# Relative-position attention: the join's moving operand stored in a row, turned by the copy ahead of it

## Chip, cores and metric

One Trainium2 chip, one of its cores. The time is device microseconds of the whole kernel on that core, from a median of three runs; the profile is of one more execution, with its own time.

## What is computed

Sixteen sequences of 1024 tokens with 256 features go through one transformer layer: layer norm with a modulation, attention with 16 heads of 16 features and learned tables for relative positions, clipped at 32 to either side, then a second norm and a feed-forward block for half of the tokens. The change touches the part of the attention that adds the values' table:

```python
rel_idx = jnp.clip(pos[None, :] - pos[:, None], -MAX_REL, MAX_REL) + MAX_REL   # MAX_REL = 32
rel_k = rel_k_emb[rel_idx]
rel_v = rel_v_emb[rel_idx]
scores = jnp.einsum('bihd,bjhd->bhij', Q, K) * inv_sqrt_dk
scores = scores + jnp.einsum('bihd,ijd->bhij', Q, rel_k) * inv_sqrt_dk
attn = jax.nn.softmax(scores, axis=-1)
ctx = jnp.einsum('bhij,bjhd->bihd', attn, V)
ctx = ctx + jnp.einsum('bhij,ijd->bihd', attn, rel_v)
```

## The kernel before

The kernel has three stages one after another: projections for all sequences, attention, and output projection with the feed-forward block. The attention stage (`attend`) runs over 64 groups, each of one sequence and four heads (`HB = 4`). All engines run the same list of steps, one step a group, and tell each other by semaphores what is ready.

In a step TensorE goes through 64 tiles `t`. For each it makes one tile of scores with keys on the partitions (`score_cols`, 128 keys by 512 queries, L942) for this group, and one tile with queries on the partitions (`score_rows`, L928) for the next group, from which VectorE takes row maxima (`tile_max`, L1145). VectorE adds the keys' table to the near part of the first kind (L1182), and ScalarE takes the exponential (L1110). After each fourth tile the products with the values are added to `ctxT`, two banks of PSUM (`values`, L953): the four heads write to partitions 0, 32, 64 and 96 on, 17 rows each (16 features and the row sum). GpSimd copies the near part of the exponentials into `dt` (L1226).

At the end of a step `relative_values` (L968, L971, L973) multiplies these near parts with the values' table. A query is written as i x 128 + 32 q + a, with i the block (`NB = 8`), q the quarter of a block and a the offset in it (0 to 31). The products stand in two banks (`RELV_BANK` and the next), the first for a below 16, the second for the rest. A bank's 512 columns are ordered a, head, i; its partitions 32 q to 32 q + 15 hold the 16 features of quarter q.

ScalarE copies the two banks to SBUF (L1128), into `relvs`, a view of the tile `ctxs`. The first copy can run while TensorE is at the second half. Then, in the next step behind its fourth tile (`JOIN_AT = 3`), TensorE adds `relvs` to the context (`join`, L993): for each quarter, each bank of `ctxT` and each head one matmul with 16 columns of the identity as the weights and 128 columns of `relvs` as the moving operand, 32 in all. Operands are fp32, and the profile has two records for each such matmul. The output goes to partitions 32 h to 32 h + 15, columns i x 128 + 32 q + a: four runs of 32. Behind the join ScalarE copies the whole context out of PSUM (`context_out`, L1092), SyncE fetches the row sums out of it by DMA (L845), VectorE inverts them at `t = 10` (L1164), and after two more DMAs GpSimd scales the context (L1238) and SyncE writes it to memory.

SyncE's queue holds, in this order within a step: the maxima's rows (L810), the loads of queries, values and keys for later groups (L680, L681, L804, L687), and then the row sums' DMA of the group before.

In every second step TensorE also builds tables for the keys' part (`table`, L901), which ScalarE copies to `dt` (`table_out`, L1075): it reads a bank ordered x, head, i in the order head, i, x, with 8 values of x.

Of the kernel before, what the change touches and what calls it, by code (L numbers as in the profile page):

```python
# [27 lines left out]
ACT = mybir.ActivationFunctionType  # L28
# [5 lines left out]
R = 32  # L34
NR = 2 * R + 1
KT = D // P
NB = S // P
HB = 4
# [713 lines left out]
def attend(nc, dr, w, ngroups=B * NG):  # L752


    with ExitStack() as ctx:
        def sb(name, shape, dt=F32):
            return ctx.enter_context(nc.sbuf_tensor(name, shape, dt))

        def sem(name):
            return ctx.enter_context(nc.semaphore(name))  # L760
# [10 lines left out]
        m1 = sb("m1", [HB * NB // 2, PAIR], BF16)  # L771
        m2 = sb("m2", [HB * NB // 2, PAIR], BF16)
        ctxs = sb("ctxs", [P, S])
        relvs = ctxs[:].rearrange("p (a h i) -> p a h i", h=HB, i=NB)
        rs = sb("rs", [P, HB * S // P])
        pp = ctx.enter_context(nc.psum_tensor("pp", [P, 8 * CH], F32))
        bank = lambda n: pp[:, n * CH:(n + 1) * CH]
        ctxT = pp[:, 0:2 * CH]
        MAX_BANKS, ST_BANKS, RELV_BANK, SPARE = (2, 3, 7), (6, 4, 5), 4, 7
# [18 lines left out]
        dve_step, pool_step, act_step = sem("dve_step3"), sem("pool_step3"), sem("act_step3")  # L798
# [13 lines left out]
        def run_steps(eng, step):  # L812


            step(0, 0, True, 4)
            n = (ngroups - 5) // 12 * 12
            if n:
                with eng.Fori(0, n // 12) as turn:
                    for k in range(1, 13):
                        step(turn * 12 + k, k % 12, False, 4)  # L820
            for g in range(n + 1, ngroups):
                step(g, g % 12, False, min(4, ngroups - 1 - g))

        def with_tables(i, left):
            return i % UNIT == 0 and left > UNIT
# [57 lines left out]
        def _(pe):  # L883
# [101 lines left out]
            def join():  # L985

                pe.wait_ge(relvs_ok, 1)
                pe.sem_inc(relvs_ok, -1)
                for q in range(4):
                    for c in range(NC):  # L990
                        for h in range(HB):
                            to = ctxT[32 * h:32 * h + DK, c * CH:(c + 1) * CH].rearrange("p (i a) -> p i a", a=P)
                            mm = pe.matmul(to[:, :, R * q:R * q + R], w["ident"][:, 32 * q:32 * q + DK],  # L993
                                           relvs[:, :, h, c * NB // 2:(c + 1) * NB // 2].rearrange("p a i -> p i a"),
                                           start=False, stop=True, skip_group_check=True)
                mm.then_inc(ctx_full, 1)

# [61 lines left out]

            run_steps(pe, step)  # L1060
            join()

        @blk.scalar
        def _(act):
            def table_out(f, b4, banks=(SPARE,)):
                act.wait_ge(d_full, f + 1)
                x0 = f * XF
                j0 = 1 if x0 < R else 0  # L1070
                j1 = NB - 1 if x0 >= R + P else NB
                i0 = 1 if x0 >= R + P else 0
                src = bank(banks[f % len(banks)]).rearrange("p (x h i) -> p h i x", h=UNIT * HB, i=NB)
                to = dt[:, b4:b4 + UNIT].rearrange("p s h j x -> p (s h) j x")
                act.activation(to[:, :, j0:j1, x0:x0 + XF], src[:, :, i0:i0 + j1 - j0, :], ACT.Copy).then_inc(dt_ok, 1)  # L1075
                if f == DF - 1:
                    act.sem_inc(d_full, -DF)

            def ring_free(q):
                act.wait_ge(pv_ok, q + 1)  # L1080
                if WIN[q]:
                    act.wait_ge(win_ok, sum(WIN[:q + 1]))

            for f in range(DF):
                table_out(f, 0, EARLY_BANKS)

            def context_out():
                act.wait_ge(ctx_full, 1)
                act.sem_inc(ctx_full, -1)
                act.wait_ge(ctxs_free, 1)  # L1090
                act.sem_inc(ctxs_free, -1)
                act.activation(ctxs[:], ctxT, ACT.Copy).then_inc(act_step, 1)  # L1092
                act.wait_ge(act_step, 1)
                act.sem_inc(act_step, -1)
                act.sem_inc(ctx_pe, 1)
                act.sem_inc(ctx_sp, 1)

            def step(g, i, first, left):
                n_win = n_plain = 0
                for t in range(NT):  # L1100
                    q = t // HB
                    if t % HB == 0 and q >= RING:
                        ring_free(q - RING)
                    if WIN[q]:
                        n_win += 1
                        act.wait_ge(added, n_win)
                    else:
                        n_plain += 1
                        act.wait_ge(st_plain, n_plain)
                    act.activation(prob[:, q % RING * HB + t % HB], bank(ST_BANKS[t % 3]), ACT.Exp,  # L1110
                                   scale=SCALE).then_inc(exp_ok, 1)
                    if t in TABLE_AT and with_tables(i, left):
                        table_out(TABLE_AT[t], (i + UNIT) % Q_BUFS)
                    if t == JOIN_AT and not first:
                        context_out()
                act.sem_inc(added, -n_win)
                act.sem_inc(st_plain, -n_plain)
                act.wait_ge(win_ok, NWIN)
                act.wait_ge(pv_ok, NQ)
                act.sem_inc(win_ok, -NWIN)  # L1120
                act.sem_inc(pv_ok, -NQ)
                if left >= 2:
                    act.sem_inc(bufs_free, 1)
                half = R // 2
                act.wait_ge(ctxs_free, 1)
                for k in range(2):
                    act.wait_ge(relv_full, k + 1)
                    act.activation(relvs[:, k * half:(k + 1) * half].rearrange("p a h i -> p (a h i)"),  # L1128
                                   bank(RELV_BANK + k), ACT.Copy).then_inc(act_step, 1)
                    act.wait_ge(act_step, k + 1)  # L1130
                    act.sem_inc(relv_free, 1)
                act.sem_inc(relvs_ok, 1)
                act.sem_inc(relv_full, -2)
                act.sem_inc(act_step, -2)

            run_steps(act, step)
            context_out()

# [626 lines left out]
def build(nc, io, out, nbatch=B):  # L1765

    dr = scratch(nc)
    with ExitStack() as ctx:
        ident = ctx.enter_context(nc.sbuf_tensor("ident", [P, P], F32))
        with ExitStack() as c1:  # L1770
            def sb(name, shape, dt=F32):
                return c1.enter_context(nc.sbuf_tensor(name, shape, dt))
            w = dict(ident=ident, mhalf=sb("mhalf", [P, NB]), rk_bc=sb("rk_bc", [P, 2, DK]), 
                     rk_col=sb("rk_col", [P, 1]), wqT=sb("wqT", [P, KT, D]), wkT=sb("wkT", [P, KT, D]),
                     wvT=sb("wvT", [P, KT, D]), wcT=sb("wcT", [P, KT, H]))
            setup_project(nc, io, dr, w)
            project(nc, io, dr, w, nbatch)
        with ExitStack() as c2:
            def sb(name, shape, dt=F32):
                return c2.enter_context(nc.sbuf_tensor(name, shape, dt))  # L1780
            w = dict(ident=ident, identb=sb("identb", [P, P], BF16), qpk=sb("qpk", [C_ROWS, Q_BUFS, HB * S], BF16),
                     kpk=sb("kpk", [C_ROWS, K_BUFS, HB * S], BF16), rkp=sb("rkp", [ROWS, TA + TB], BF16),
                     rvt=sb("rvt", [P, XW, DK]), rvb=sb("rvb", [P, 2, DK]),
                     q_in=[c2.enter_context(nc.semaphore(f"q_in{i}")) for i in range(Q_BUFS)],
                     k_in=[c2.enter_context(nc.semaphore(f"k_in{i}")) for i in range(K_BUFS)])
            setup_attend(nc, io, dr, w)
            attend(nc, dr, w, nbatch * NG)
        with ExitStack() as c3:
            def sb(name, shape, dt=F32):
                return c3.enter_context(nc.sbuf_tensor(name, shape, dt))  # L1790
            w = dict(ident=ident, mhalf2=sb("mhalf2", [P, NB]), before=sb("before", [P, P]), woT=sb("woT", [P, KT, D]),
                     w1=sb("w1", [P, KT, F]), w2=sb("w2", [P, FT, D]), b1c=sb("b1c", [P, FT]),
                     bias=sb("bias", [3, 2, 2, D], BF16), ones3=sb("ones3", [3, P], BF16), wr_bc=sb("wr_bc", [P, D]))
            setup_ffn(nc, io, w)
            ffn(nc, io, dr, out, w, nbatch)
# [23 lines left out]
```

## Time and profile before

| | us |
|---|---|
| median of three runs | 6292.54 |
| lowest, highest | 6285.91, 6294.28 |
| profiled execution | 6314.37 |
| its span | 6312.6 |

| engine | busy us | share of the span |
|---|---|---|
| PE (TensorE) | 5825.6 | 92% |
| DVE (VectorE) | 4298.5 | 68% |
| ACT (ScalarE) | 3310.2 | 52% |
| POOL (GpSimd) | 1270.5 | 20% |

Busy shares are averages over the three stages. The attention stage lies between some 600 and 5450 us. In rows of the trace, PE is a matmul and PEld the load of its weights; `idle before <-X` is how long the engine did nothing ahead of the group of instructions, and what it waited for; a q behind an engine's name is its sequencer, "issue" is a wait for nothing that the profile shows. Matmuls overlap, so the sum of their means is more than the time they take.

### The profile page before, as it was taken

To read this page: it belongs to the slowest core of one execution; us is meant where nothing else is said; L and a number is where in the kernel's file an instruction comes from. 1 tells how busy PE (TensorE), PEld (TensorE's weight loads), DVE (VectorE), ACT (ScalarE), POOL (GpSimd) and SP (SyncE) were. 2 spreads that over 40 slices of the span, in tenths; PEclk is the share of its full clock that TensorE was granted. 3 is DMA by queue.
4 is the path that set the end of the run, shared out by engine and by line. 5 is a ranking of instruction groups with operands and counts; after the bars stand their busy time and mean duration, and the time that the engine had idled before them with its cause. 6 is when DMAs were issued, how large, how long until landed. Compare 5 with 4: busy or idle time off the path is not lost. (4 is left out here: it accounts for less than half of the span.)

```text
span 6312.6 us, 164034 instructions
## 1 busy us (share of the span) xinstructions
PE 5825.6 (92%) x67980; PEld 3195.9 (51%) x67980; DVE 4298.5 (68%) x9391; ACT 3310.2 (52%) x5811; POOL 1270.5 (20%) x1297
## 2 busy tenths in 40 slices
PE   5887999999999999999999999999999999578987
PEld 2444455555455555555555555555555555355554
DVE  4765766676676766666776767766676677278885
ACT  2553555565565666555665655655565565222221
POOL 2443111111111111111111111111111111033343
PEclk8997999999999999999999999999999999899998
DMA  3445122222222222222222222222222221234443
GB/s 119 176 175 145 19 38 41 42 40 36 37 36 38 36 36 36 37 41 40 40 40 37 36 38 36 36 40 42 39 40 36 36 38 21 67 111 124 137 137 93
DMA packets 283112, 377.95 MB, mean 60 GB/s; under 512 B 131102, under 2 KB 218368, under 8 KB 269572
## 3 DMA queue, kind: packets, MB, share of 16 engines
q1 hardware_dynamic: 270084, 342.40, 25.1%
q0 software_dynamic: 12288, 25.21, 1.6%
q8 instruction: 521, 8.54, 0.6%
q14 instruction: 219, 1.79, 0.1%
HBM read 244.04 MB, written 129.62 MB: 59 GB/s over the span
## 5 line engine op out<-in xcount | busy, mean ns | idle before, releaser
L1145 DVE TENSOR_REDUCE tmax<-pp 128x1 f32<-128x512 f32 x4096 | 2748.6, 685 | 624.5 <-PE pp L928 586.8
L1110 ACT ACTIVATE prob<-pp 128x512 f32<-128x512 f32 x4096 | 2373.1, 598 | 1096.8 <-DVE pp L1182 685.1
L942 PE MATMUL pp<-qpk,kpk 98*128 98x512 bf16 (+5 forms) x6656 | 1647.8, 310 | 46.1 <-ACT prob L1110 22.3
L928 PE MATMUL pp<-kpk,qpk 96*128 96x512 bf16 (+7 forms) x5632 | 1588.9, 327 | 6.0 <-PEq L908 1.4
L1182 DVE TENSOR_TENSOR pp<-pp,dt 128x160 f32<-128x160 f32 (+2 forms) x2560 | 796.4, 312 | 675.0 <-PE pp L942 659.6
L1226 POOL COPY dt<-prob 128x768 f32<-128x768 f32 (+2 forms) x640 | 434.5, 679 | 4030.3 <-PE pp L953 4030.3
L953 PE MATMUL pp<-prob,vs 128*17 128x512 f32 (+3 forms) x11264 | 1081.2, 484 | 0.2 <-PEq L1047 0.2
L942 PEld LDWEIGHTS pp<-qpk,kpk 98*128 98x128 bf16 (+1 forms) x6656 | 552.5, 100 | 863.3 <-ACT prob L1110 577.0
L928 PE MATMUL pp<-identb,dt 128*32 128x32 bf16 (+1 forms) x5632 | 803.9, 202 | 4.1 <-issue 4.1
L928 PEld LDWEIGHTS pp<-identb,dt 128*32 128x32 bf16 (+1 forms) x5632 | 445.8, 95 | 693.7 <-issue 554.5
L928 PEld LDWEIGHTS pp<-kpk,qpk 96*128 96x128 bf16 (+1 forms) x5632 | 550.1, 100 | 267.8 <-DVE tmax L1145 62.0
L968 PE MATMUL pp<-dt,rvt 128*16 128x32 f32 x16384 | 525.5, 244 | 56.9 <-issue 56.1
L968 PEld LDWEIGHTS pp<-dt,rvt 128*16 128x16 f32 x16384 | 493.2, 107 | 120.0 <-issue 119.7
L971 PE MATMUL pp<-dt,rvt 128*16 128x28 f32 x4096 | 511.4, 244 | 18.1 <-issue 18.1
L973 PE MATMUL pp<-dt,rvt 128*16 128x28 f32 x4096 | 509.1, 243 | 10.7 <-issue 10.6
L901 PE MATMUL pp<-qpk,rkp 96*128 96x64 bf16 x6144 | 474.1, 233 | 33.5 <-PEq L891 33.5
L1075 ACT ACTIVATE dt<-pp 128x512 f32<-128x512 f32 (+1 forms) x768 | 440.8, 580 | 80.3 <-PE pp L901 71.6
L1128 ACT ACTIVATE ctxs<-pp 128x512 f32<-128x512 f32 x128 | 77.7, 607 | 694.1 <-PE pp L973 694.1
L901 PEld LDWEIGHTS pp<-qpk,rkp 96*128 96x128 bf16 x6144 | 367.8, 111 | 103.7 <-issue 34.0
L973 PEld LDWEIGHTS pp<-dt,rvt 128*16 128x16 f32 x4096 | 370.5, 118 | 16.6 <-issue 16.6
L971 PEld LDWEIGHTS pp<-dt,rvt 128*16 128x16 f32 x4096 | 355.2, 115 | 17.3 <-issue 17.3
L953 PEld LDWEIGHTS pp<-prob,vs 128*17 128x17 f32 x11264 | 266.3, 116 | 172.8 <-issue 151.2
(143 smaller groups left out, 4786.8 us busy)
## 6 DMA issues: line engine op xcount, KB each, us to landing
qpk<-q_parts SPq DMA_DIRECT2D x384, 128.0 KB
kpk<-k_parts SPq DMA_DIRECT2D x384, 128.0 KB, 7.2
xin<-in_L_attn_x_dram SPq DMA_DIRECT2D x32, 1024.0 KB, 5.7
rb<-recip_by_head SPq DMA_DIRECT2D x256, 128.0 KB, 2.7
q_parts<-part SPq DMA_DIRECT2D x96, 256.0 KB, 2.2
k_parts<-part SPq DMA_DIRECT2D x96, 256.0 KB, 2.3
v_by_block<-vout SPq DMA_DIRECT2D x128, 128.0 KB, 1.7
rb<-v_by_block SPq DMA_DIRECT2D x64, 256.0 KB, 7.2
```

The source lines that it names most:

```text
L901: mm = pe.matmul(out[:, k], w["rkp"][0:ROWS, at:at + P], q[:, a], start=True, stop=True)
L928: mm = pe.matmul(o, l, r, start=(n == 0), stop=(n == len(mms) - 1), skip_group_check=True)
L942: mm = pe.matmul(to, kpk[0:rows, b3, at:at + P], queries(qpk[0:rows, b4], h, lo, hi), start=(n == 0), stop=True, skip_group_check=True)
L953: mm = pe.matmul(ctxT[32 * h:32 * h + DK + 1, lo:hi], vs[:, b2, jb, :, far * HB + h], prob[:, q % RING * HB + h, lo - c * CH:hi - c * CH], ...
L968: pe.matmul(out[32 * q:32 * q + DK], w["rvt"][:, XW - 1 - x], win[:, :, :, x], start=True, stop=(0 < q < 3), skip_group_check=True)
L971: pe.matmul(out[0:DK, :, 1:NB], w["rvt"][:, XW - 1 - x], win[:, :, 0:NB - 1, x], start=False, stop=True, skip_group_check=True)
L973: mm = pe.matmul(out[96:96 + DK, :, 0:NB - 1], w["rvt"][:, XW - 1 - a], win[:, :, 1:NB, a], start=False, stop=True, skip_group_check=True)
L1075: act.activation(to[:, :, j0:j1, x0:x0 + XF], src[:, :, i0:i0 + j1 - j0, :], ACT.Copy).then_inc(dt_ok, 1)
L1110: act.activation(prob[:, q % RING * HB + t % HB], bank(ST_BANKS[t % 3]), ACT.Exp, scale=SCALE).then_inc(exp_ok, 1)
L1145: v.tensor_reduce(tmax[:, t // NC, t % NC:t % NC + 1], bank(banks[t % len(banks)]), AX, ALU.max).then_inc(s_free, 1)
L1182: v.tensor_tensor(cols, cols, dt[:, i % Q_BUFS, h, jb, x0:x0 + hi - lo], ALU.add).then_inc(added, 1)
L1226: pool.tensor_copy(dt[:, b4, :, jb, x0:x0 + hi - lo], prob[:, s0:s0 + HB, lo - c * CH:hi - c * CH]).then_inc(pool_step, 1)
```

## The change

`relvs` gets another order of its columns. Before, it was ordered a, head, i, as the bank is; now it is head, i, a. The join's moving operand, for which i and a are wanted with a innermost, was a view with steps of 32 values for a and one value for i; now it is a plain slice of 128 columns. The turning is done by ScalarE's copy: it reads the bank with a step of 32 values for a, and writes runs of 16 values with a step of 32. Number and size of all instructions stay the same.

```diff
         ctxs = sb("ctxs", [P, S])
-        relvs = ctxs[:].rearrange("p (a h i) -> p a h i", h=HB, i=NB)
+        relvs = ctxs[:].rearrange("p (n a) -> p n a", a=R)
...
                             mm = pe.matmul(to[:, :, R * q:R * q + R], w["ident"][:, 32 * q:32 * q + DK],
-                                           relvs[:, :, h, c * NB // 2:(c + 1) * NB // 2].rearrange("p a i -> p i a"),
+                                           relvs[:, h * NB + c * NB // 2:h * NB + (c + 1) * NB // 2],
                                            start=False, stop=True, skip_group_check=True)
...
                     act.wait_ge(relv_full, k + 1)
-                    act.activation(relvs[:, k * half:(k + 1) * half].rearrange("p a h i -> p (a h i)"),
-                                   bank(RELV_BANK + k), ACT.Copy).then_inc(act_step, 1)
+                    act.activation(relvs[:, :, k * half:(k + 1) * half],
+                                   bank(RELV_BANK + k).rearrange("p (a n) -> p n a", a=half), ACT.Copy).then_inc(act_step, 1)
```

## Rows read from the trace of the kernel before

**Rows 1.** The page: its head.

```profile
span 6312.6 us, 164034 instructions
```

**Rows 2.** Busy time by stage: the attention stage alone.

```profile
core 0: us, PE busy (x) PEld busy (x) DVE busy (x) ACT busy (x) POOL busy (x), PEclk, DMA share, GB/s
...
600.00:5450.00 4850.00, 4699.19 (x63980) 2508.78 (x63977) 3313.06 (x6912) 2837.78 (x5040) 731.77 (x833) 0.98 0.23 37
```

**Rows 3.** Groups by line and shape: after the bar, busy us, mean ns.

```profile
L953 PE MATMUL pp<-prob,vs 128*17 128x512 f32 x5120 | 669.1, 602 | 0.2 <-PEq L1047 0.2
...
L968 PE MATMUL pp<-dt,rvt 128*16 128x32 f32 x16384 | 525.5, 244 | 56.9 <-issue 56.1
L971 PE MATMUL pp<-dt,rvt 128*16 128x28 f32 x4096 | 511.4, 244 | 18.1 <-issue 18.1
...
L1075 ACT ACTIVATE dt<-pp 128x512 f32<-128x512 f32 x512 | 302.8, 597 | 22.3 <-PE pp L901 17.4
...
L993 PE MATMUL pp<-ctxs,ident 128*16 128x128 f32 x4096 | 235.1, 394 | 1.7 <-PEq L988 0.9 <-issue 0.8
...
L953 PE MATMUL pp<-prob,vs 128*17 128x128 f32 x2048 | 105.7, 278 | 0.0
...
L1128 ACT ACTIVATE ctxs<-pp 128x512 f32<-128x512 f32 x128 | 77.7, 607 | 694.1 <-PE pp L973 694.1
...
L1092 ACT ACTIVATE ctxs<-pp 128x1024 f32<-128x1024 f32 x64 | 65.5, 1023 | 175.2 <-ACTq L1091 175.2
```

**Rows 4.** TensorE in order of time around one join: start us, us, instruction.

```profile
3143.17 3.66 PE L993 MATMUL pp<-ctxs,ident 128*16 128x128 f32 x64
3146.76 0.40 PE L942 MATMUL pp<-qpk,kpk 98*128 98x512 bf16 x1
```

**Rows 5.** VectorE in order of time around the same join.

```profile
3144.04 0.68 DVE L1145 TENSOR_REDUCE tmax<-pp 128x1 f32<-128x512 f32 x1
3147.61 1.89 DVE L1145 TENSOR_REDUCE tmax<-pp 128x1 f32<-128x512 f32 x3 [2.89 <-PE pp L928]
```

**Rows 6.** ScalarE in order of time around the same join.

```profile
3147.08 1.02 ACT L1092 ACTIVATE ctxs<-pp 128x1024 f32<-128x1024 f32 x1 [2.32 <-ACTq L1091]
3148.38 1.09 ACT L1110 ACTIVATE prob<-pp 128x512 f32<-128x512 f32 x2 [0.28 <-PE pp L942]
```

**Rows 7.** TensorE in order of time: whole and split sums of products.

```profile
3004.87 1.06 PE L953 MATMUL pp<-prob,vs 128*17 128x512 f32 x8
3005.86 0.41 PE L942 MATMUL pp<-qpk,kpk 101*128 101x256 bf16 x2
...
3008.33 1.07 PE L953 MATMUL pp<-prob,vs 128*17 128x128 f32 x16
```

**Rows 8.** Busy time of a stretch of `relative_values`: counts in brackets.

```profile
2987.00:2989.00 2.00, 2.00 (x111) 2.00 (x106) 0.32 (x1) 0.61 (x1) 0.00 (x0) 1.00 0.06 12
```

**Rows 9.** ScalarE around the step before another join (starting at 2994.96 us).

```profile
2992.53 0.60 ACT L1128 ACTIVATE ctxs<-pp 128x512 f32<-128x512 f32 x1 [3.63 <-PE pp L973]
2993.76 1.09 ACT L1110 ACTIVATE prob<-pp 128x512 f32<-128x512 f32 x2 [0.63 <-ACTq L1134]
```

**Rows 10.** TensorE there: the fourth tile of weights' rows and the join.

```profile
2994.41 0.40 PE L942 MATMUL pp<-qpk,kpk 98*128 98x512 bf16 x1
...
2994.96 3.66 PE L993 MATMUL pp<-ctxs,ident 128*16 128x128 f32 x64
```

**Rows 11.** SyncE's DMA issues around that join.

```profile
2994.66 2.99 SPq L687 DMA_DIRECT2D kpk<-k_parts  x6
3000.18 0.62 SPq L845 DMA_DIRECT2D rs<-ctxs  x1
```

**Rows 12.** Row sums' tile over the run: DMA issue to landing.

```profile
DMA to landing us min/median/max: 1.4/1.4/3.5
```

**Rows 13.** VectorE there: the reciprocal.

```profile
3005.49 0.34 DVE L1164 RECIPROCAL rs<-rs 128x32 f32<-128x32 f32 x1
```

**Rows 14.** Idle time before the reciprocal over the run: us, times.

```profile
  DVEq L1163: 28.6, 3
```

## The prediction

> **What bounds the kernel now.** I read the busy time by stage first, then the groups by line and shape, then the order of time on each engine around one join. The attention stage is 4850 of the profiled 6312.6 us [rows 1, 2]. In it TensorE is busy for 4699 us, VectorE for 3313 and ScalarE for 2838, and the granted clock is 0.98, so TensorE sits at or next to its upper level of 2.4 GHz. A busy TensorE is not a TensorE at its peak, so the next question is whether the join, the only TensorE work that the change touches, lies on the path, and at which rate it runs.
>
> It lies on the path, alone. A join is one stretch of 64 matmul records: 32 matmuls, each of which has two records because its operands are fp32. With 64 groups that makes the 4096 records of the group of L993 [rows 3]. Its first record starts at 3143.17 and the next score matmul at 3146.76, 3.59 us later [rows 4]. In that stretch VectorE ends its last tile at 3144.72 and then waits 2.89 us for TensorE [rows 5]; ScalarE waits 2.32 us before it can copy the context out [rows 6]. Both start again only behind the join. I went through the joins of the trace one by one: 57 of the 64 showed nearly whole (the others have records missing), each full one takes 3.59 us to the next score matmul, and 2.89 and 2.32 us are the smallest idle times of the two engines. So a shorter join is a shorter group, as long as it gets shorter by less than these.
>
> **The matmuls of the join.** Four heads write to four different 32-partition quarters, and the records of four heads run side by side. A quarter thus sees 16 records of 128 columns, 2048 columns. The comparison is `values`, which also has fp32 operands, the same quarters and a weight block of 17 columns. A whole piece there has 8 records of 512 columns, 1024 columns a quarter, and takes 0.99 us to the next score matmul; a split piece, with half its records of 128 and half of 384 columns, again 1024 a quarter, has the same length, 1.07 against 1.06 us [rows 7]. So records of 128 columns cost what their columns cost and nothing for being short.
> - Per column where the moving operand lies in a row: (602 - 278) ns / (512 - 128) = 0.844 ns, about two clocks [rows 3]. Fixed part: 0.99 - 1024 x 0.844 ns = 0.13 us.
> - Per column in the join: (3.59 - 0.13) us / 2048 = 1.69 ns, about four clocks. Record by record it shows too: 394 ns against 278 for the same 128 columns [rows 3].
>
> The change makes the moving operand lie in a row: today consecutive columns read `relvs` 128 bytes apart, and afterwards the 128 columns are 128 neighbouring fp32 values. With the price of the row for such an operand the join takes 2048 x 0.844 ns + 0.13 = 1.86 us, 1.73 less than 3.59. From the mean records instead it would be 16 x (394 - 278) ns = 1.86 us less; I take 1.73 and keep 1.86 as the upper end.
>
> On the SBUF side the Trainium skill ("SBUF — State Buffer", Specifications (TRN2)) says that cachelines have 16 bytes and that full bandwidth wants at least two hits in a line. By that rule today's operand has one hit a line and the new one four; the doubled cost per column in the join agrees with it.
>
> **Can so many short records be supplied?** The new join needs a record each 27 ns (1.73 us / 64). The stretch of `relative_values` runs 111 in 2.00 us, 18 ns each, with a weight load each [rows 8]. So neither the supply of instructions nor the weight load stops it. But that stretch also loses time in "issue": 56.1 us before L968, 18 and 11 before L971 and L973, together 85 us over 24,576 records, 3.5 ns a record [rows 3]. The join loses 0.8 us in all of them today, at half the pace [rows 3]. If it lost as much per record as `relative_values`, 4096 x 3.5 ns = 14 us would go back. I take half of it, 7 us, as the two paces lie on either side of the new one.
>
> **The copies on ScalarE.** The change moves the turning to L1128. It now reads its bank at a step of 128 bytes and writes 32 runs of 16 values. The second of these copies is on the path: it ends at 2993.13, the first exponential follows at 2993.76 to about 2994.36, and TensorE's fourth row of scores starts at 2994.41, behind it, with the join at its heels [rows 9, 10]. What it gets longer by comes back 64 times. The nearest row is the table's copy at L1075, which reads PSUM at a step of 256 bytes and writes short runs, 8 values each, for the same 128x512: 597 ns mean, against 607 for L1128 now [rows 3]. So I take nothing. Bounds: 10 ns less (the difference of the two means), and at the other end the doubling that the step cost TensorE, on the part that grows with the columns: 1023 - 607 = 416 ns for 512 more [rows 3], 64 x 0.42 = 27 us. The first copy runs under `relative_values`.
>
> **What is late next.** VectorE keeps 2.89 - 1.73 = 1.16 us of idle time in the join, ScalarE 0.59, so neither becomes the bound of it. The row sums' DMA is issued 5.22 us after the start of the join (3000.18 against 2994.96), behind the loads of the keys, whose issue ends at 2997.65 [rows 10, 11]. Afterwards it would be issued at 3.49, still behind 2.69, but nearer to their traffic. It lands within 3.5 us at worst [rows 12], so at 6.99, and VectorE's reciprocal, 10.53 today, would want it at 8.80 [rows 13]: 1.8 us to spare, cost nothing. The semaphores, the number of instructions and SyncE's and GpSimd's queues are as before.
>
> **Sum.** 64 x 1.73 = 111 us, less 7 for the supply, is 104 us. The profiled execution took 6314.4 us (span 6312.6), so it would take 6210. That is 21.8 us above the median of the runs, 6292.5, from which I take the same 104: **6188.5 us**.
>
> **Rivals.**
> 1. *The join stays as it is, since its output sets the pace.* Each record also writes four runs of 32 columns, 512 bytes apart, and that isn't changed. Then four clocks a column remain, and the time is 6292 us. Against it: L971 writes four runs of 7 columns with a gap after each, L968 32 in one run, both with a stepped moving operand, and both take 244 ns [rows 3]; breaks in the output cost nothing that can be seen there. For it: no row has an unbroken moving operand and a broken output in fp32. The Trainium skill ("PSUM — Partial Sum Buffer", Specifications (TRN2)) has a rule for this rival: any non-contiguous access pattern of PSUM slows matmuls much; by it the join would keep its 3.59 us. L968 and L971 speak against it here. Chance 0.07.
> 2. *ScalarE's turned copy costs more than the join gives.* Place: the second copy of L1128, ahead of the first exponential. It decides from 1.73 us more per copy, that is if each column cost five times as much (0.42 us to 2.15). At eight times it is 7 x 0.42 = 2.9 us more, net 1.2 us x 64 = 78 us slower: 6370 us. L1075 speaks against it. Chance 0.02.
> 3. *Part of it is handed back by the row sums.* If the DMA, issued nearer to the loads, lands 2.3 us later than its worst one, VectorE waits 0.5 us at the reciprocal, with the sums and maxima of the following tiles queued behind it and TensorE waiting for their banks: 64 x 0.5 = 32 us back if nothing catches it up, 72 us gained, 6220 us. It takes hold from 5.3 us to landing, where 1.4 is the median. Chance 0.07, with a copy that is up to twice as long per column in it (27 us back, 6215 us).
>
> **How the numbers follow.** Forecast 0.84, and rivals 0.07, 0.02 and 0.07. The forecast's own range goes from 64 x 1.86 = 119 us gained (6173) to 111 - 14 us with 10 us for the spread of the runs (8 us before), 87 us gained: 6205. As that holds somewhat over 8 in 10 only if I am right about the terms, I let it reach towards rival 3: 6173 to 6212. A measurement of this kernel tells about 0.2% from no change, 13 us. Faster: 0.84 + 0.07 = 0.91; within it: 0.07; slower: 0.02.
>
> **What would show each step.** The record of L993 falls from 394 ns to about 278, and the stretch from its first record to the next score matmul from 3.59 to about 1.86 us; if it stays at 394, rival 1 holds. L1128 stays near 600 ns; every 0.1 us more is 6 us. VectorE's idle time behind the join falls from 2.89 to about 1.2 us, not to 0. Idle time before L1164 beyond the 28.6 us of now [rows 14] would be rival 3, and "issue" before L993 the term of the supply. `values`, `relative_values` and the scores should keep their lengths. The prediction is wrong if TensorE's time in the join falls and the group's length doesn't follow.

## The result: 0.8% faster, less than half of what was forecast

The changed kernel takes 6245.0 us in the median of five runs (6231.7 to 6257.7), against 6293.7 us for the kernel before. The ratio is 0.9922, with a 95% interval from 0.9901 to 0.9944: 49 us gained (35 to 62), where 104 were forecast and the range began at 6212. The profiled execution has a span of 6253.6 us, 59.0 less than before [rows 1].

The page and the groups by line and shape of the kernel after, to be read against [rows 3] (same columns):

```profile
span 6253.6 us, 164034 instructions
...
L993 PE MATMUL pp<-ctxs,ident 128*16 128x128 f32 x4096 | 147.4, 296 | 5.4 <-issue 4.5 <-PEq L988 0.9
...
L1128 ACT ACTIVATE ctxs<-pp 128x512 f32<-128x512 f32 x128 | 76.4, 597 | 687.3 <-PE pp L973 687.3
```

The record of the join fell from 394 to 296 ns, not to 278, and the group has more idle time in "issue" (4.5 us against 0.8). ScalarE's turned copy takes 597 ns, no more than before. TensorE in order of time around a join of the kernel after, then VectorE and ScalarE in the same stretch:

```profile
2964.56 1.94 PE L993 MATMUL pp<-ctxs,ident 128*16 128x128 f32 x64
2966.43 0.40 PE L942 MATMUL pp<-qpk,kpk 98*128 98x512 bf16 x1
```

```profile
2967.28 1.89 DVE L1145 TENSOR_REDUCE tmax<-pp 128x1 f32<-128x512 f32 x3 [1.25 <-PE pp L928]
...
2975.03 0.35 DVE L1164 RECIPROCAL rs<-rs 128x32 f32<-128x32 f32 x1 [1.59 <-DVEq L1163]
```

```profile
2966.75 1.02 ACT L1092 ACTIVATE ctxs<-pp 128x1024 f32<-128x1024 f32 x1 [0.67 <-ACTq L1091]
```

This join is what the prediction described: 1.87 us from its first record to the next score matmul, against 3.59 [rows 4], and both other engines still idle behind it. But the second fence shows a new wait: VectorE stands still for 1.59 us before the reciprocal of the row sums, which had no wait in nearly all groups before [rows 14]. And not all joins look like this one. TensorE around a second and a third join of the kernel after, and the busy time of the third (columns: stretch and its length, PE and PEld busy, DVE, ACT and POOL busy, granted clock, DMA share, GB/s):

```profile
3111.76 1.48 PE L993 MATMUL pp<-ctxs,ident 128*16 128x128 f32 x42
3113.74 0.84 PE L993 MATMUL pp<-ctxs,ident 128*16 128x128 f32 x22 [0.50 <-issue]
3114.52 0.40 PE L942 MATMUL pp<-qpk,kpk 98*128 98x512 bf16 x1
```

```profile
1472.48 3.62 PE L993 MATMUL pp<-ctxs,ident 128*16 128x128 f32 x64
1476.03 0.40 PE L942 MATMUL pp<-qpk,kpk 98*128 98x512 bf16 x1
```

```profile
1472.48:1476.03 3.55, 3.55 (x65) 2.54 (x65) 0.77 (x2) 0.60 (x1) 0.00 (x0) 0.50 1.04 145
```

The second join has a gap in the middle, in which TensorE waits for nothing that the profile shows: 2.76 us in all. The third runs at a granted clock of 0.50, the 1.2 GHz level, from end to end, and takes 3.55 us, hardly less than the 3.59 from before the change. What TensorE did before that clock fell, in the same columns:

```profile
1465.00:1469.00 4.00, 1.94 (x76) 1.58 (x69) 0.00 (x0) 0.20 (x1) 0.00 (x0) 1.00 1.00 131
1469.00:1472.48 3.48, 3.48 (x15) 1.14 (x13) 3.04 (x7) 2.19 (x4) 0.00 (x0) 0.53 1.33 150
```

At the start of the step it was busy for 1.94 of 4.00 us; then the clock went down, and the join came while it was down.

The table has the time from first record to next score matmul for each of the 63 joins that have one (the last join ends the stage), and VectorE's idle time before each reciprocal but the last, from the order of time in both traces. All 64 joins have their 64 records in both; in the kernel before, 61 of the 63 take 3.58 to 3.64 us, and two with gaps 3.75 and 4.92:

| us, sum over 63 groups | before | after |
|---|---|---|
| first record of the join to the next score matmul | 228.0 | 144.2 |
| of it, over the shortest join: joins wholly or partly at the lower clock | 0.2 (17 joins) | 15.0 (16 joins) |
| of it, over the shortest join: gaps at the full clock | 1.5 (2 joins) | 10.9 (18 joins) |
| VectorE idle before the reciprocal | 1.5 | 23.7 |
| first join to last join | 4706.7 | 4652.6 |

The joins gave 83.8 us, not 108 (63 x 1.71). 22.2 us came back before the reciprocal. That leaves 61.6, and the stage got 54.1 shorter; the remaining 7.5 us are spread over single groups and I have no cause for them.

### The profile page after: what moved, and what is told of

Same layout as the page of the kernel before. It is cut to its first block and busy times, and to the rows that moved or that the text cites. A ratio compares the mean times of both kernels' runs of the same rounds, so it can differ in the third digit from the quotient of the medians.

```text
span 6253.6 us, 164034 instructions
## 1 busy us (share of the span) xinstructions
PE 5748.2 (92%) x67980; PEld 3183.7 (51%) x67980; DVE 4299.8 (69%) x9391; ACT 3309.9 (53%) x5811; POOL 1268.7 (20%) x1297
```

## The experiments

My theory after the result: the undisturbed join is as forecast, the copy is free, and the missing half has three parts. The loads of queries and keys end at a time that doesn't depend on the join, and the row sums land behind them; the same traffic holds up TensorE's instructions; and joins that meet the lower clock don't profit. The rivals were a dearer copy, slack on VectorE that would make its wait harmless, and gaps that belong to places in the instruction stream.

### The copy alone

```diff
+        stepped = ctxs[:].rearrange("p (a h i) -> p a h i", h=HB, i=NB)
...
-                                           relvs[:, h * NB + c * NB // 2:h * NB + (c + 1) * NB // 2],
+                                           stepped[:, :, h, c * NB // 2:(c + 1) * NB // 2].rearrange("p a i -> p i a"),
```

> The kernel after with ScalarE's turned copy kept, and the join reading with the steps of before (so it reads the turned values in a wrong order: its sums of the values' table are left wrong). Theory A (the copy costs nothing, all of the gain is the operand that lies in a row): 6294 us as before, within 0.2%, L1128 near 597 ns, join to next score matmul 3.59 us. Theory B (the turned copy takes part of the gain back, as the whole gain was 49 us where 104 were expected): slower than before by up to 50 us, with L1128 longer.

6300.1 us in the median, a ratio of 1.0004 (0.9995 to 1.0014) to the kernel before. The group of the copy (one line lower here, as a line was added) and of the join:

```profile
L1129 ACT ACTIVATE ctxs<-pp x128: 597/597/599, 725.8 to 5433.3; 128x512 f32<-128x512 f32 x128
```

```profile
L994 PE MATMUL pp<-ctxs,ident 128*16 128x128 f32 x4096 | 235.0, 394 | 0.9 <-PEq L989 0.9
```

Theory A holds: the turned copy takes 597 ns each time and costs nothing that can be seen (9 us at most by the interval), and the change's effect is in the operand. This kernel also has stepped joins at the lower clock. One of them, in order of time, and its busy time:

```profile
5014.31 3.66 PE L994 MATMUL pp<-ctxs,ident 128*16 128x128 f32 x64
5017.90 0.42 PE L943 MATMUL pp<-qpk,kpk 98*128 98x512 bf16 x1
```

```profile
5014.31:5017.90 3.59, 3.59 (x65) 2.13 (x65) 0.77 (x2) 0.60 (x1) 0.00 (x0) 0.50 1.00 144
```

At 0.50 from end to end it takes 3.59 us, as it does at 1.00 [rows 4]. So the price of the stepped operand is a time, 1.69 ns a column at either level, and not the four clocks as which the prediction read it. At 1.2 GHz two clocks a column are 1.67 ns, and there the row gains next to nothing (3.55 us above). That is how the kernel before hid its joins at the lower clock.

### The reciprocal later on VectorE's queue

```diff
-JOIN_AT, INVERT_AT, SCALE_AT, VALUES_AT = 3, 10, 7, 1
+JOIN_AT, INVERT_AT, SCALE_AT, VALUES_AT = 3, 13, 7, 1
```

> The kernel after with the reciprocal of the row sums three tiles later on VectorE's queue (INVERT_AT 13, not 10), some 3 us. Theory A (the row sums' DMA lands behind the loads of queries and keys, which end some 8.8 us after the start of the join however long it is; VectorE waits for it 23.7 us in 26 of 63 groups): the waits are gone or nearly, and 15 to 22 us come back, 6223 to 6230 us against the 6245 of after. Theory B (VectorE has slack there and catches up): 6245 us, same as after.

6218.7 us, ratio 0.9877 (0.9859 to 0.9896) to a before of 6299.9: by the ratios 28 us faster than the kernel after (0.0045 x 6299), give or take 18 by the two intervals, with 15 to 22 expected. Idle time before the reciprocal over the whole run, of the kernel after and of this one; the one wait that stays is the last group's, which has no tiles behind it:

```profile
  DVEq L1163: 50.7, 27
```

```profile
  DVEq L1163: 24.9, 1
```

The joins are as in after (146.1 us, 15 at the lower clock, 20 with gaps). The wait was on the path, and VectorE had no slack for it: theory B falls.

### Loads of queries and keys behind the row sums

```diff
-            def finish(g):
+            def finish(g, behind=lambda: None):
...
+                behind()
...
+                def loads():
+                    if left >= 3:
+                        load_q(sp, dr, w, g + 3, (i - 1) % Q_BUFS)
+                    if left >= 2:
+                        load_k(sp, dr, w, g + 2, (i - 1) % K_BUFS)
                 if not first:
-                    finish(g - 1)
+                    finish(g - 1, loads)
```

`behind()` stands after the four DMAs that broadcast the reciprocals, and the two loads at the end of a step are taken out.

> The kernel after with the loads of queries and keys (not of values) moved on SyncE's queue to behind the row sums' three DMAs of the same step, so that no such load is under way in the join or ahead of the row sums. Theory A (their traffic delays the row sums alone): VectorE's 23.7 us before the reciprocal are gone, the gaps inside joins stay (18 joins, 10.9 us), 15 to 22 us faster than after, 6225 us. Theory B (their traffic also delays TensorE's instructions): the gaps go as well, 25 to 33 us faster than after, 6215 us. In both the 16 joins at half clock stay (15 us).

6547.4 us, ratio 1.0395 (1.0378 to 1.0412): much slower, a miss of mine. The queries that the table of the keys' part needs at tile 14 are now loaded too late. Who waited for whom (us, times, longest):

```profile
PE pp L903 <- PEq L893: 318.2, 30, 11.6
```

For the question it still gave an answer: its 63 joins have no gap at all (131.4 us, 13.4 of them over the shortest from 12 joins at the lower clock), and there is no wait before the reciprocal. So both the gaps and the wait of the row sums hang on this traffic, with the reserve that this kernel's timing is another one in much else.

### The join in two halves

```diff
-                    if t == JOIN_AT and not first:
-                        join()
+                    if t in (JOIN_AT - 1, JOIN_AT) and not first:
+                        join((range(2), range(2, 4))[t - JOIN_AT + 1])
```

> The kernel after with the join in two halves, two quarters of the block behind tile 2 and two behind tile 3. Theory A (the gaps inside joins come from 128 short instructions in a row being used up faster than they are supplied): the gaps shrink, and VectorE and ScalarE idle less, as one tile's work lies between the halves: 8 to 15 us faster than after. Theory B (the gaps come from places in the instruction stream, whatever lies around them): same as after within 0.2%. The joins at half clock should stay.

6236.3 us, ratio 0.9906 (0.9891 to 0.9922): 10 us faster than after by the ratios, but the intervals of the two overlap. The time fits theory A, but its mechanism isn't there: the gaps didn't shrink. The shortest join is 2.48 us here, with one tile's work between the halves, and 25 of the 50 joins at the full clock take longer, by 20.5 us in all; 13.9 us of that are gaps inside the halves, against 8.9 inside the joins of after, counted the same way. What did shrink is VectorE's idle time before the reciprocal, 13.0 us here, 10.7 less than in after, which is as much as the gain.

### The size of the step

Both kernels read the join's moving operand out of the same tile at a step of 2 or 4 fp32 values:

```diff
-                                           relvs[:, h * NB + c * NB // 2:h * NB + (c + 1) * NB // 2],
+                                           ctxs[:, 128 * (h % 2) + c:128 * (h % 2) + c + 2 * P:2],
```

```diff
+                                           ctxs[:, 128 * h + c:128 * h + c + 4 * P:4],
```

> The kernel after with the join's moving operand read at a step of two fp32 values (8 bytes) instead of one, out of the same tile; its sums of the values' table are left wrong. Theory A (what costs is that each column has a 16-byte line for itself): undisturbed joins 1.87 us, as after. Theory B (any step costs): 3.59 us.

> The same with a step of four fp32 values (16 bytes). Theory A: 3.59 us at either clock, as in the kernel before with its 128 bytes, and 16 joins at half clock cost nothing more. Theory B (the size of the step matters beyond a line): between 1.87 and 3.59 us.

The groups of the join, step 2 first, then step 4:

```profile
L993 PE MATMUL pp<-ctxs,ident 128*16 128x128 f32 x4096 | 146.1, 292 | 4.9 <-issue 3.9 <-PEq L988 0.9
```

```profile
L993 PE MATMUL pp<-ctxs,ident 128*16 128x128 f32 x4096 | 246.9, 406 | 1.4 <-PEq L988 0.9 <-issue 0.5
```

One run each, 6243.0 and 6304.9 us against a before of 6288.1, so the traces have to decide. The shortest join takes 1.94 us at step 2 and 3.75 at step 4, and the 15 joins at the lower clock take 3.76 in the mean there. Theory A holds both times: two columns out of 16 bytes are nearly as good as a row, one column out of 16 bytes costs the doubling, and 16 bytes are no better than 128. The 0.07 and 0.16 us over the 1.87 and 3.59 that it named are unexplained. This is also what the Trainium skill ("SBUF — State Buffer", Specifications (TRN2)) says with its cachelines of 16 bytes that want two hits; the runs add the size of the penalty. Both kernels wait as theory A of e2 has it: 24.5 us before the reciprocal with the short join, none with the long one.

### Keys alone behind the row sums, and queries where no table waits

The first of these takes only `load_k` into `loads()`. The second takes the queries along, those of two groups in every second step, so that loads of queries are near every second join only; the loads of keys at the end of a step are taken out in both:

```diff
+                def loads():
+                    if left >= 3 and i % UNIT:
+                        load_q(sp, dr, w, g + 3, (i - 1) % Q_BUFS)
+                    if left >= 2:
+                        load_k(sp, dr, w, g + 2, (i - 1) % K_BUFS)
...
-                    if left >= 4:
+                    if left >= 4 and i % UNIT:
```

> The kernel after with the loads of keys alone moved on SyncE's queue to behind the row sums' three DMAs; those of queries stay where they are, so that the wait of e3 (the table's matmuls for the queries of the group three ahead) is not made. Theory A (traffic of loads delays the row sums): VectorE's wait before the reciprocal falls from 23.7 us to under 3. Theory B (it also delays TensorE's instructions, as the 18 joins with gaps in after and none in e3 say): half of the gaps or more go, from 10.9 us. Together 20 to 30 us faster than after, 6223 to 6230 us by a before of 6299.

> As e7, and the loads of queries moved too in those steps where no table waits for them (every second). Theory A and B together: no wait before the reciprocal, nearly no gaps inside joins in half the groups more than in e7, 25 to 35 us faster than after. If the loads only shift the contention to other places (TensorE's tiles behind the broadcast), it is not faster than e7.

| | median us | ratio to before (interval) | joins, us | at the lower clock, us over the shortest | gaps | before the reciprocal |
|---|---|---|---|---|---|---|
| after | 6245.0 | 0.9922 (0.9901 to 0.9944) | 144.2 | 15.0 (16) | 10.9 (18) | 23.7 |
| keys late | 6195.6 | 0.9844 (0.9828 to 0.9859) | 141.6 | 15.2 (14) | 8.1 (16) | 0.0 |
| loads where free | 6174.1 | 0.9818 (0.9804 to 0.9831) | 132.0 | 10.6 (9) | 3.5 (8) | 0.0 |

SyncE's DMA issues around a join of the second one, where the broadcast (L853) now comes before the loads, unlike in [rows 11]:

```profile
2927.13 0.61 SPq L845 DMA_DIRECT2D rs<-ctxs  x1
...
2936.07 1.71 SPq L853 DMA_DIRECT2D rb<-recip_by_head  x4
2938.01 2.72 SPq L680 DMA_DIRECT2D qpk<-q_parts  x6
...
2941.29 2.63 SPq L687 DMA_DIRECT2D kpk<-k_parts  x6
```

With the keys moved the wait of the row sums is gone, as theory A has it. Only a quarter of the gaps went with them, less than expected; they went to a third with the queries moved too. Both kernels gain more than the waits in my table: 49 us over after with 26 in the table, and 65 us with 36.

What makes a join have gaps? The DMA share alone does not. In after 47 joins run at the full clock; 18 of them have gaps, and of the 29 without, 27 also have a share over 0.5. With hardly any traffic there are none: none in the 28 joins of the last kernel at the full clock with a share under 0.3, and none in e3. The trace holds one thing more, a DMA queue of the kind "instruction", q8, with 521 packets of 16 KB. The packets keep pace with TensorE, which has 260 records (matmuls and weight loads, median) from one to the next, so I take them for fetches of its instructions. Around the second join shown above (3111.76), and around a join of e3 that has such a packet in about the same place:

```profile
q8 instruction: 1, 0.02, 6.0%
```

```profile
q8 instruction: 1, 0.02, 3.0%
```

The first is of the stretch 3110.4 to 3112.2 in after, the second of 1519.4 to 1521.4 in e3. Shares are of 16 engines, so the packets take 1.7 and 1.0 us. All 18 joins with gaps in after have a packet of 1.6 us or more that starts 1.1 to 2.7 us ahead of the join, and 5 of the 29 others have. In e3 twelve joins have a packet in this place, of 1.3 us at most, and no gap. In the kernel before 20 joins have a long packet there, and 2 a gap: its join takes a record every 56 ns, not every 29. So the gaps want three things at once, a fetch at that place, traffic that makes it long, and the short join. This is read from the traces; no run moves the fetches alone.

### The kernel before with the same move, and everything together

> The kernel before (join stepped, copy as it was) with the loads of queries and keys moved as in e8. Theory A (the traffic costs nothing in the kernel before, as its row sums have room and its join has no gaps, so that the 65 us between after and e8 are what the change had met): same as before within 0.3%. Theory B (the move of the loads is worth as much without the change, by relief elsewhere): 40 to 65 us faster than before, and the change on top of it is still worth about 50 us.

6278.9 us, ratio 0.9969 (0.9959 to 0.9979): the move of the loads alone, with the stepped join, is worth 20 us, near theory A and not quite zero. Its joins (226.5 us) and the wait before its reciprocal (none) account for 3 of the 20. So most of the gain that my table doesn't hold is there without the change as well, about 17 us of relief in other places, which I haven't traced; of the 65 us some 12 stay open, about as much as the noise of these differences.

With the loads out of the way the change itself is worth 0.9818 / 0.9969 = 0.9848, 95 us (85 to 106 by the two intervals). The joins of the two profiles differ by 226.5 - 132.0 = 94.5 us.

> e8 with the join in two halves (e4) and the reciprocal at 13 (e2). The waits that these two took away are mostly gone in e8 already (8 joins with gaps, 3.5 us, no wait before the reciprocal; 9 joins at half clock, 10.6 us): 5 to 12 us faster than e8 if the halves still help where one tile's work lies between them, else the same as e8.

6185.2 us, ratio 0.9824 (0.9808 to 0.9840), the same as the loads alone (0.9818). Splitting the join and the later reciprocal together bring nothing once the loads are moved.

## Why the prediction missed

**Right.** The join lies on the path alone, and its undisturbed length fell from 3.59 to 1.87 us (1.86 forecast), with VectorE's idle time from 2.89 to 1.17 at the least, as the order of time has it, and ScalarE's from 2.32 to 0.60. The copy on ScalarE costs nothing (e1). The output in four runs of 32 columns doesn't set the pace, so rival 1 is out, and by e1 rival 2. The rule of the Trainium skill on non-contiguous patterns of PSUM ("PSUM — Partial Sum Buffer", Specifications (TRN2)) would, as the prediction read it, have kept the join at 3.59 us; no slowing by such an output can be seen here at 1.87.

**Wrong: "What is late next", the row sums.** I took their DMA to land within 3.5 us at worst, out of [rows 12], and the cost as nothing. That row is of another transfer. It comes from the view of the tile `rs`, which two DMAs touch: L845 fetches the row sums into it, and L848 sends the reciprocals out of it. The view of line L845 holds no landing at all, and that of L848 holds the whole row, 1.4/1.4/3.5 us. The issues of the kernel after between 2964 and 2980 us show it too (size of one, then us to landing):

```profile
kpk<-k_parts SPq DMA_DIRECT2D x6, 128.0 KB, 7.0
rs<-ctxs SPq DMA_DIRECT2D x1, 16.0 KB
recip_by_head<-rs SPq DMA_DIRECT2D x1, 16.0 KB, 1.4
```

The transfer ahead of the fetch was the one to read. The page of the kernel before has it:

```profile
kpk<-k_parts SPq DMA_DIRECT2D x384, 128.0 KB, 7.2
```

By that median, keys whose issue ends 2.69 us after the start of the join land at 9.9 us, an estimate (in that group the last of them landed at 9.2), long after the 6.99 us at which the prediction had the row sums. In the group of the kernel after shown above the fetch of the row sums was issued at 2968.06 and VectorE had them at 2975.03, 7 us later. SyncE's issues there, and the DMA share (the column before the last) in the stretches behind the join:

```profile
2964.39 2.90 SPq L687 DMA_DIRECT2D kpk<-k_parts  x6
2968.06 0.61 SPq L845 DMA_DIRECT2D rs<-ctxs  x1
```

```profile
2969.00:2971.00 2.00, 2.00 (x18) 0.57 (x16) 1.17 (x3) 1.12 (x3) 0.63 (x1) 1.00 1.15 164
2971.00:2973.00 2.00, 2.00 (x23) 1.33 (x27) 2.00 (x6) 1.30 (x3) 1.65 (x3) 1.00 0.68 98
2973.00:2975.00 2.00, 2.00 (x18) 0.80 (x10) 0.45 (x1) 0.49 (x1) 0.64 (x1) 1.00 0.17 33
```

The DMA engines are full until some 8 us after the start of the join, and the row sums come when that ends: in all 26 groups with a wait the reciprocal starts 0.2 to 0.5 us (median 0.3) after the last load of keys has landed. And that landing has not moved with the join: it lies 8.4 us after the join's start in the median before the change, and 8.7 after it. What fixes the row sums is the end of the loads, not their own issue. The reciprocal was at 10.53 us after the join's start and had room; at 8.8 it has none. That is rival 3, to which I gave 0.07 and 32 us; it cost 22 us in the profile, and 28 by e2.

**Wrong: the join's rate for all 64 groups.** I read the granted clock of the stage, 0.98, as "at or next to its upper level" for the join, and saw 3.59 us in nearly every join. Together these hid that 17 joins were wholly or partly at the lower clock: the stepped operand costs 1.69 ns a column at either level. The new operand costs two clocks. 16 joins thus kept 2.81 us in the mean instead of 1.87, 15 us in all. I had concluded "about four clocks" from the joins at the upper level without looking for one at the lower.

**Mis-sized: the supply of instructions.** I allowed 7 us with 14 as the upper end, and the gaps took 10.9. The term was right in kind. I had put it down to the pace alone; e3 and e8 show that it also hangs on the DMA traffic near the join, and in the traces the gaps go with long fetches of instructions.

Forecast 111 us; less 15 for the clock, 9.4 more in gaps and 22.2 for the row sums is 64; the stretches from first to last join in the two profiles differ by 54, and the medians by 49, so some 10 us have no cause here. With the loads moved the gaps fall to 3.5 us and the wait to nothing, and 95 us are measured (85 to 106): the forecast of 104 less the 10.6 us that the lower clock costs there is 93.

## What to carry to other kernels

When a step in which everything stands still gets shorter, list each transfer that was issued before it and must land behind it, and ask what its landing is fixed to: its own issue moves with the step, the traffic ahead of it doesn't. Look at the landings in the groups in question, and check that a summary row is of the transfer that you mean: a tile's view can hold a second one. And a rate measured at one clock level is a rate only once it has been looked at on the other level: an instruction that takes the same time at both hides the clock, and a change that makes it faster at the upper level alone brings the clock back in.

## What was not expected of the hardware

- A moving operand in fp32 with 16 or more bytes between columns costs 1.69 to 1.77 ns a column at both levels of TensorE's clock (64 records: 3.59 us at 128 bytes, 3.75 at 16); with 4 or 8 bytes it takes 1.87 and 1.94 us at the upper level and up to 3.55 at the lower.
- TensorE's instructions can come late under heavy DMA traffic: a packet of 16 KB on the queue of their fetches takes 1.7 us beside the loads and 1.0 without, and all 18 of 63 joins with gaps at the full clock (10.9 us) had such a long fetch 1.1 to 2.7 us ahead. The joins without traffic had no gap (all in e3, 28 of e8).
- A DMA of 16 KB had its data used 7 us after its issue behind 1 MB of loads, and 2.2 us after it in the last group, which has no loads ahead (issue 5389.6, reciprocal 5391.8 in after).
